# Graph layers on one core: one-hot packs stored with the chunk innermost, and the weighted one-hots in three bf16 parts

### Which function is being tuned?

```python
# N = 3125 nodes, 100000 directed edges (src, dst), 32 per node on average, 128 features
edge_index = stack([src, dst])
x = layernorm(x + L0(x, edge_index))            # complex layer, run twice:
#   nbrs = (neighbours sorted by node).reshape(N, 32 or 33 each); out = w0*h + sum_k w[1+k] * h[nbrs[:, k]]
x = layernorm(x + L1(x, edge_index))            # h[row] * norm summed over col: segment_sum, relu, layernorm
x = layernorm(x + L2(x, edge_index))            # segment_max of h[src] - h[dst], then two small MLPs
# L3: every edge carries a drawn float32 weight
degree = segment_sum(ew, row) + 1
norm = degree[row]**-0.5 * ew * degree[col]**-0.5
out = segment_sum((x @ W)[col] * norm[:, None], row)
x = layernorm(x + out)
```

### What was edited?

- All packs change their layout from (chunk, column) to (column, chunk): the six chunks of a pack lie beside each other. The row of constants `iota_bf` is replaced by `each_value`, in which each constant stands six times. The matmuls read their weights and columns with a step of six elements.
- In the last layer the low one-hots and the weighted ones become bf16: the edge weights are split in three bf16 parts on DVE ahead of the packs, one DVE multiply writes the three products of a pack (3 x 450), and each chunk takes three bf16 matmuls with the same weights (`low`) in place of one float32 matmul.
- The split of the first layer's features moves from POOL to PE and ACT: PE subtracts the parts so far with the negated identity, ACT rounds.
- The second layer's gather of whole rows waits for the last one-hot.
- The two FFN weights share a tile that holds a pack before; they are loaded after the last build of the second layer.

```diff
-        iota_bf = sb("iota_bf", [P, P], BF16)
+        each_value = sb("each_value", [P, P, PACK], BF16)
+        neg_ident = sb("neg_ident", [P, P], BF16)
...
         def pack(memory):
 
-            return (memory[:, 0:PL].rearrange("p (c f) -> p c f", c=PACK),
-                    memory[:, PL:PL + PC].rearrange("p (c f) -> p c f", c=PACK))
+            return (memory[:, 0:PL].rearrange("p (f c) -> p f c", c=PACK),
+                    memory[:, PL:PL + PC].rearrange("p (f c) -> p f c", c=PACK))
...
         def weighted_pack(m, a):
-            return (m[:, a:a + WLOW].rearrange("p (c f) -> p c f", c=PACK),
-                    m[:, a + WLOW:a + WLOW + WCODE].rearrange("p (c f) -> p c f", c=PACK),
-                    m[:, a + WLOW + WCODE:a + WLOW + WCODE + WCODE // 2].bitcast(BF16).rearrange("p (c f) -> p c f", c=PACK))
+            bits = m[:, a:a + WMEMORY].bitcast(BF16)
+            return (bits[:, 0:WLOW].rearrange("p (f c) -> p f c", c=PACK),
+                    bits[:, WLOW:WLOW + 3 * WCODE].rearrange("p (k f c) -> p k f c", k=3, c=PACK),
+                    bits[:, WLOW + 3 * WCODE:WLOW + 4 * WCODE].rearrange("p (o f c) -> p o f c", o=1, c=PACK))
...
+            sp.wait_ge(built_taken, 2 * RG * RS)
+            sp.dma_start(w_ffn1, ffn1_w).then_inc(loaded["ffn"], 16)
...
-            for j in range(-(-T // 2)):
-                a, b = 2 * j, min(2 * j + 2, T)
-                whole = stage_pair[:, a:b, :]
-                high, mid, low = (part[:, a:b, :] for part in split_pair)
-                pool.wait_ge(a_taken, AJ["pair", j] + 1)
-                split(pool.tensor_copy(high, whole))
-                split(pool.tensor_tensor(whole, whole, high, ALU.subtract))
-                split(pool.tensor_copy(mid, whole))
-                pool.tensor_tensor(low, whole, mid, ALU.subtract).then_inc(split_done, 1)
...
+            pool.wait_ge(pack_ready[OH - 1], 2 * (2 * RG * RS // OH))
             gather_whole_rows(0)
...
+            for j, part in pair_parts:
+                b = a_bank(("pair", j, part))
...
+                                   start=False, stop=part == 0)
+                    for above in range(part):
+                        mm = pe.matmul(o, neg_ident[:, :], split_pair[above][:, t, :], start=False, stop=above == part - 1)
...
                 for c in range(PACK):
-                    mm = pe.matmul(bank[4 + i % CBANKS][:, c * CT:(c + 1) * CT], packs[i % OH][0][0:CE, c, :],
-                                   packs[i % OH][1][0:CE, c, :], start=True, stop=True)
+                    mm = pe.matmul(bank[4 + i % CBANKS][:, c * CT:(c + 1) * CT], packs[i % OH][0][0:CE, :, c],
+                                   packs[i % OH][1][0:CE, :, c], start=True, stop=True)
...
                 for c in range(PACK):
-                    mm = pe.matmul(bank[4 + n % CBANKS][:, c * CT:(c + 1) * CT], low[0:CE, c, :], code[0:CE, c, :],
-                                   start=True, stop=True)
+                    for k in range(3):
+                        mm = pe.matmul(bank[4 + n % CBANKS][:, c * CT:(c + 1) * CT], low[0:CE, :, c], code[0:CE, k, :, c],
+                                       start=k == 0, stop=k == 2)
...
-            each_low = iota_bf[0:CE, :].rearrange("p (o c) -> p o c", o=1).to_broadcast((CE, PACK, P))
-            each_code = iota_bf[0:CE, 0:CT].rearrange("p (o c) -> p o c", o=1).to_broadcast((CE, PACK, CT))
+            each_low, each_code = each_value[0:CE, :, :], each_value[0:CE, 0:CT, :]
...
-                    v = v[0:CE, own].rearrange("p (c o) -> p c o", o=1).to_broadcast((CE, PACK, width))
+                    v = v[0:CE, own].rearrange("p (o c) -> p o c", o=1).to_broadcast((CE, width, PACK))
                     dve.tensor_tensor(out_ap[0:CE, :, :], v, each, ALU.is_equal).then_inc(pack_ready[u], 1)
...
-                dve.tensor_tensor(code[0:CE, :, :], found[0:CE, :, :], values(weights_turned[kind], CT), ALU.mult)\
-                    .then_inc(wcode_ready[n % WRING], 1)
+                parts = weight_parts[kind][0:CE, :, own].rearrange("p k (o c) -> p k o c", o=1)
+                dve.tensor_tensor(code[0:CE, :, :, :], found[0:CE, :, :, :].to_broadcast((CE, 3, CT, PACK)),
+                                  parts.to_broadcast((CE, 3, CT, PACK)), ALU.mult).then_inc(wcode_ready[n % WRING], 1)
...
+            for kind in range(2):
+                dve.wait_ge(a_taken, AJ[f"w{kind}", -(-MT // 4) - 1] + 1)
+                high, mid, low = (weight_parts[kind][0:CE, k, :] for k in range(3))
+                rest = weights_turned[kind][0:CE, :]
+                step(dve.tensor_copy(high, rest))
+                step(dve.tensor_tensor(rest, rest, high, ALU.subtract))
+                step(dve.tensor_copy(mid, rest))
+                step(dve.tensor_tensor(low, rest, mid, ALU.subtract))
```

More of the change, by code:

```diff
@@ L85 @@
 NVEC = 23
+PAIR_JOBS = -(-T // 2)
 WP = 12
@@ L159, in gnn_kernel @@
         w_upd = sb("w_upd", [P, 2, P])
-        w_ffn1 = sb("w_ffn1", [P, FFN])
-        w_ffn2 = sb("w_ffn2", [P, FFN // P, P])
+        w_ffn = sb("w_ffn", [P, 2 * FFN])
+        w_ffn1 = w_ffn[:, 0:FFN]
+        w_ffn2 = w_ffn[:, FFN:2 * FFN].rearrange("p (c f) -> p c f", c=FFN // P)
         wt_all = sb("wt_all", [P, 5, P])
@@ L208, in gnn_kernel @@
                       for i in range(2)]
-        stage_pair = shared[:, 0:2 * NP].rearrange("p (t f) -> p t f", f=2 * P)
         split_pair = [flat(r).bitcast(BF16).rearrange("p (t f) -> p t f", f=2 * P) for r in (R1, R2, R3)]
@@ L243, in gnn_kernel @@
         PL, PC = PACK * P, PACK * CT
-        pack_extra = sb("pack_extra", [P, PL + PC], BF16)
         def pack(memory):
-            return (memory[:, 0:PL].rearrange("p (c f) -> p c f", c=PACK),
-                    memory[:, PL:PL + PC].rearrange("p (c f) -> p c f", c=PACK))
+            return (memory[:, 0:PL].rearrange("p (f c) -> p f c", c=PACK),
+                    memory[:, PL:PL + PC].rearrange("p (f c) -> p f c", c=PACK))
         packs0 = [pack(oh_memory[:, u * (PL + PC):(u + 1) * (PL + PC)]) for u in range(OH)]
         packs1 = [pack(m.bitcast(BF16)) for m in (flat(coef[0]), flat(coef[1]), flat(wt_all), flat(looked_up))]
-        packs1 += [pack(pack_extra[:, :])]
+        packs1 += [pack(w_ffn[:, :].bitcast(BF16))]
         turned0 = (low_turned, code_turned)
@@ L260, in gnn_kernel @@
                         for i in range(2)]
-        W0_AT, STAGE1_AT, W1_AT, STAGE0_AT = 4 * HALF, 6 * HALF, 6 * HALF + MW, 6 * SF - MW
-        weights_turned = [sort_memory[:, a:a + CHUNKS0] for a in (W0_AT, W1_AT)]
+        PARTS_AT = [4 * HALF, 7 * HALF]
+        STAGE0_AT, STAGE1_AT = 6 * SF - MW, PARTS_AT[1]
+        weight_parts = [sort_memory[:, a:a + 3 * HALF].bitcast(BF16).rearrange("p (k n) -> p k n", k=3) for a in PARTS_AT]
+        weights_turned = [shared[:, a:a + CHUNKS0] for a in (8192, 8192 + CHUNKS0)]
         weights_stage = [sort_memory[:, a:a + MW] for a in (STAGE0_AT, STAGE1_AT)]
-        assert W1_AT + CHUNKS0 <= 6 * SF and STAGE0_AT >= STAGE1_AT + MW and STAGE0_AT >= 5 * SF
+        assert 8192 + 2 * CHUNKS0 <= RC * T and STAGE0_AT >= STAGE1_AT + MW and STAGE0_AT >= 5 * SF
+        assert PARTS_AT[1] + 3 * HALF <= 6 * SF
         WLOW, WCODE = PACK * P, PACK * CT
+        WMEMORY = (WLOW + 4 * WCODE) // 2
         def weighted_pack(m, a):
-            return (m[:, a:a + WLOW].rearrange("p (c f) -> p c f", c=PACK),
-                    m[:, a + WLOW:a + WLOW + WCODE].rearrange("p (c f) -> p c f", c=PACK),
-                    m[:, a + WLOW + WCODE:a + WLOW + WCODE + WCODE // 2].bitcast(BF16).rearrange("p (c f) -> p c f", c=PACK))
-        wpacks = [weighted_pack(flat(m), a) for m in (R1, R3) for a in (0, WLOW + WCODE + WCODE // 2)]
+            bits = m[:, a:a + WMEMORY].bitcast(BF16)
+            return (bits[:, 0:WLOW].rearrange("p (f c) -> p f c", c=PACK),
+                    bits[:, WLOW:WLOW + 3 * WCODE].rearrange("p (k f c) -> p k f c", k=3, c=PACK),
+                    bits[:, WLOW + 3 * WCODE:WLOW + 4 * WCODE].rearrange("p (o f c) -> p o f c", o=1, c=PACK))
+        wpacks = [weighted_pack(flat(m), a) for m in (R1, R3) for a in (0, WMEMORY)]
         weighted_cols = [shared[:, i * T * WRC:(i + 1) * T * WRC].rearrange("p (t r) -> p t r", t=T) for i in range(2)]
@@ L284, in gnn_kernel @@
         ajobs += [(k, g) for g in range(G) for k in ("h1r", "h1i")]
-        ajobs += [("pair", j) for j in range(-(-T // 2))]
+        pair_parts = [(k - part, part) for k in range(PAIR_JOBS + 2) for part in range(3) if 0 <= k - part < PAIR_JOBS]
+        ajobs += [("pair", j, part) for j, part in pair_parts]
         ajobs += [(k, j) for k in ("low", "code") for j in range(-(-MT // 4))]
@@ L314, in grows @@
             return buf[:, 4 * g:4 * g + GW[g] // P, :]
-        loaded = {k: sem(f"loaded_{k}") for k in ("edges", "x", "weights", "vectors", "t")}
+        loaded = {k: sem(f"loaded_{k}") for k in ("edges", "x", "weights", "vectors", "t", "ffn")}
         x_zeroed = sem("x_zeroed")
```

(56 more changed lines are left out.)

### What does the profiler show before the change?

How to read it: one execution, slowest core, us unless ns; L and a number is a source line. 1 busy time by engine, 2 the same in 40 slices (tenths; PEclk the granted TensorE clock), 3 DMA queues, 4 the chain that set the end, 5 groups by cost and what they waited for, 6 DMA issues and landing times.

```text
span 3417.5 us, 39425 instructions
## 1 busy us (share of the span) xinstructions
PE 2131.6 (62%) x13469; PEld 1645.9 (48%) x13469; DVE 2778.4 (81%) x4173; ACT 638.3 (19%) x1150; POOL 1266.2 (37%) x1094
## 2 busy tenths in 40 slices
PE   4000699999957626333333333333585999999996
PEld 3000355555523314323222322222355999999996
DVE  8999999324999954888887888897438899989998
ACT  2000333200034401111111111111121222223221
POOL 4200300230009923777777777777540000003000
PEclk8555699997989965555555555555685999989998
DMA  1000121141400002555555555555400000001000
GB/s 47 0 0 13 60 102 68 44 167 46 170 7 14 0 19 72 150 155 148 150 151 152 149 147 150 148 147 153 98 25 0 1 1 1 1 1 40 1 1 20
DMA packets 158386, 240.99 MB, mean 71 GB/s; under 512 B 68579, under 2 KB 85621, under 8 KB 155822
## 3 DMA queue, kind: packets, MB, share of 16 engines
q10 hardware_dynamic: 59328, 108.03, 9.9%
q0 software_dynamic: 32832, 60.12, 7.6%
q1 hardware_dynamic: 66093, 71.03, 6.2%
HBM read 154.90 MB, written 84.17 MB: 70 GB/s over the span
## 4 chain that ended last, share of the span: by engine, by line
PE 38%; POOL 25%; DVE 21%; issue 12%; DMA 3%; ACT 0%; DVEq 0%; POOLq 0%; SPq 0%; ACTq 0%
POOL shared L607 19%; PE bank L1017 13%; PE bank L1024 8%; PE bank L769 6%; POOL T L634 6%; DVE sort_memory L1396 3%; DVE sort_memory L1397 3%; PE bank L772 3%; DMA shared<-table,idx 2%; PE bank L690 1%; PE bank L692 1%; PE bank L745 1%; DMA idx<-m_dram 1%; DVE sort_memory L1383 1%; DVE sort_memory L1371 1%
## 5 line engine op out<-in xcount | busy, mean ns | idle before, releaser
L607 POOL DMA_INDIRECT shared<-table,idx x816 | 823.5, 1009 | 350.2 <-issue 242.0
L852 PE MATMUL bank<-ident,shared 128*128 128x128 f32 x816 | 227.5, 434 | 679.4 <-DMA shared<-table,idx 679.4
L634 POOL DMA_INDIRECT T<-row_scan,last_row x50 | 221.6, 4433 | 876.4 <-DMA row_scan<-T 861.8
L1017 PEld LDWEIGHTS bank<-R 99*128 99x128 f32 x4200 | 543.0, 201 | 6.0 <-issue 3.3
L1017 PE MATMUL bank<-R 99*128 99x75 f32 x4200 | 533.3, 281 | 5.2 <-DVE R L1794 3.1
L852 PEld LDWEIGHTS bank<-ident,shared 128*128 128x128 f32 x816 | 146.1, 217 | 760.6 <-DMA shared<-table,idx 756.3
L1575 DVE TENSOR_TENSOR_SCAN shared<-shared,bank 128x512 f32<-128x512 f32 x204 | 261.1, 1280 | 185.5 <-PE bank L852 125.9
L1024 PE MATMUL bank<-shared,R 128*128 128x216 f32 (+1 forms) x1500 | 338.6, 356 | 0.0
L1791 DVE TENSOR_TENSOR R<-sort_memory,iota_bf 99x768 f32<-99x768 bf16 x350 | 334.1, 954 | 0.0
L1180 ACT ACTIVATE shared<-bank 128x512 f32<-128x512 f32 x204 | 121.8, 597 | 962.5 <-PE bank L860 953.5
L1256 ACT ACTIVATE shared<-bank 128x450 f32<-128x450 f32 x350 | 197.2, 563 | 550.3 <-PE bank L1017 550.3
(11 more groups left out here) (344 smaller groups left out, 2837.7 us busy)
## 6 DMA issues: line engine op xcount, KB each, us to landing
shared<-restart_max ACTq DMA_DIRECT2D x208, 256.0 KB, 3.7
scan<-shared ACTq DMA_DIRECT2D x204, 256.0 KB, 3.4
shared<-count_dram SPq DMA_DIRECT2D x10, 2812.5 KB, 9.9
count_dram<-shared SPq DMA_DIRECT2D x7, 2812.5 KB, 8.2
shared<-table,idx POOLq DMA_INDIRECT x816, 3.3
idx<-m_dram SPq DMA_DIRECT2D x204, 2.0 KB
T<-keep_rows SPq DMA_DIRECT2D x2, 1575.0 KB, 6.7
row_scan<-T SPq DMA_DIRECT2D x12, 256.0 KB, 3.1
```

The costliest lines, as they stand in the source:

```text
L607: pool.indirect_dma_start(rows[:, s, j, :], None, table_dram, bass.IndirectOffsetOnAxis(ap=idx[s][:, j:j + 1], axis=0))\
L634: pool.indirect_dma_start(whole_rows[:, t, :], None, row_scan, bass.IndirectOffsetOnAxis(ap=last_row[:, t:t + 1], axis=0))\
L852: mm = pe.transpose(bank[s][:, j:512:4], rows[:, s, j, :], ident[:, :])
L1017: mm = pe.matmul(bank[4 + n % CBANKS][:, c * CT:(c + 1) * CT], low[0:CE, c, :], code[0:CE, c, :], start=True, stop=True)
```

### How fast was the old version?

| | |
|---|---|
| median of 3 runs | 3417.42 us (3415.71 to 3417.44) |
| span of the profiled execution | 3417.5 us |
| busy PE / DVE / ACT / POOL | 62% / 81% / 19% / 37% |
| first layer's builds and sums, 400 to 550 us | PE 150.00, DVE 142.75 us busy, granted clock 1.00 |
| second layer with builds, 1000 to 1150 us | PE 104.84, DVE 150.00, POOL 120.06 us busy, granted clock 1.00 |
| last layer, 2800 to 3100 us | PE 297.28, DVE 275.88 us busy, granted clock 0.97 |
| last layer, chain that ended last | `L1017 x24` begins at 2801.32, 2826.54 and 2851.76 us: 25.22 us for a group of 12 packs |
| POOL line 634 (gather of whole rows), 860 to 1290 us | 25 instructions, 189.8 us; the first 167.11 us, each later one 0.94 us and 0.30 us apart |
| DVE sort, min and max of 512 float32 | 250 each, 729 and 752 ns |

### Did it help?

Slower: a run takes 6.6% more time than it did.

| | before | after |
|---|---|---|
| median | 3417.43 us | 3647.28 us (3636.76 to 3654.86, 4 runs) |
| ratio | | 1.0657, 95% interval 1.061 to 1.0704 |
| span of the profiled execution | 3417.5 us | 3635.0 us |
| busy PE / DVE | 2131.6 / 2778.4 us | 2523.9 / 2429.8 us |

The account below looks back on a forecast made before the run. PE was taken to bound the first and last layers, DVE the second until PE's 1.0 us binds. The terms +10 - 70 - 132 - 5 made about -200 us: 3215 us predicted, range 3120 to 3340.

Parts of the forecast that it names:

- forecast to save 132 us: Last layer: about 0.4 us saved on each of 350 packs, 140 us, less 8 us for splitting the weights.
- DVE takes half as long per element on bf16 operands that lie beside each other: DVE pack builds: neighbouring bf16 operands halve about 1.0 ns per element; last layer's writes take about 1.55 us a pack.
- Eighteen bf16 matmuls of the last layer at some 50 ns, 1.7 us a pack: Last layer on PE: builds take 0.9 us, sums stay at 0.8, so 1.7 us a pack instead of 2.10.
- Splitting the weights costs 8 us: Last layer: splitting the weights takes 8 us off the 140 us saved there.
- The first layer loses some 10 us, as PE is full there: First layer: faster DVE gains nothing; slightly slower matmul reads at step six cost some 10 us over 175 packs.
- The second layer gains 70 us, as DVE is its limit: Second layer: PE's own 1.0 us binds instead of 1.41 us a pack; 170 packs save about 70 us.
- The gather's wait costs almost nothing, as DVE's one-hots starve it anyway: Second layer: the first gather ended only with the one-hots, so the wait costs almost nothing; its 31 us tail stays.
- Taking the split off POOL frees the sort, 5 us: Sort: POOL's split no longer runs beside it, saving perhaps 5 us.
- The named way to the other side: Build matmuls in all three layers: 12-byte reads take about 85 ns instead of 40, about 3490 us; slower given 0.10.

### Why was the prediction wrong?

The main cause: TensorE reads the 75 moving columns of each build matmul at a step of six bf16 elements, 12 bytes. That takes a bf16 build matmul from 37 ns in the kernel before to 105 ns, and the last layer, forecast to save 132 us, lost 232. With the same packs, the same number of matmuls and the same DVE work, but columns and weights read at step one (which mixes the chunks up, so it shows the price of the read and no usable kernel), it took 3098 us instead of 3647, 9.7% less than the kernel before; with only the columns put at step one it took 3124 us, with only the weights 3612 us.

Point by point:

- *DVE takes half as long per element on bf16 operands that lie beside each other.* Right. The comparison of 768 went from 0.95 to 0.55 us and that of 450 from 0.63 to 0.39, so the 318 more elements cost 0.16 us instead of 0.32; a pack's three instructions of the last layer take 1.54 us where DVE is the limit, forecast 1.55. The Trainium skill, VectorE: DVE Perf Modes, section "What auto-detection actually checks", asks for 16-bit tensors with step one, and the traces agree.
- *Eighteen bf16 matmuls of the last layer at some 50 ns, 1.7 us a pack.* This is the step that failed. The 50 ns came from no measurement of a strided read. The eighteen take 1.89 us, 105 ns each, and a pack 2.67 us at full clock (32.07 us for 12) instead of the 2.10 us of before: 0.57 us a pack lost where 0.4 was to be gained. The columns alone make it so: 102 to 103 ns at step six, 71 ns at step four, 36 to 41 ns at step two, 34 to 41 ns at step one, all with weights at step one. 75 columns at step six span 900 bytes, at step four 600: 0.114 and 0.118 ns per byte spanned. At that price step two would take 35 ns, about what a matmul takes anyway.
- *The clock.* The forecast had no term for it. The granted clock of the last layer, away from its start and its middle, was 1.00 before (2700 to 3000 us) and 0.87 after (2662 to 3062 us). The builds take as long at either level (252 of them in 26.80 us at a granted clock of 0.50, 106 ns each), but the sums between them take 1.55 us instead of 0.74. Twelve packs then take up to 36.2 us instead of 32.07; added up over the 25 groups of twelve that can be followed in the chain, about 48 us. The half-clock start of the layer goes the other way: its first 14 packs took 26.8 us of builds instead of 36.1, 9 us won. With columns at step one, two or four the clock of the settled stretch was 1.00. Why it falls at step six in the last layer, when PE has no idle time there, and not in the first layer, where the same columns left it at 1.00, stays open.
- *Splitting the weights costs 8 us.* Right: the eight DVE instructions run from 2592.65 to 2600.78 us, ahead of the first pack. So the last layer adds up to 192 us for the 336 packs behind the first 14, 48 for the clock and 8 for the split, less 9 for the start: 239 us, 7 more than the 232 measured; those 7 were not traced.
- *The first layer loses some 10 us, as PE is full there.* Right in kind, too small: 150 packs with sums beside them take 1.78 us instead of 1.37, 62 us lost. The first 25 have no sums beside them and take 0.77 instead of 1.41 us each, as DVE writes them faster: 16 us won. The layer lost 45.5 us.
- *The second layer gains 70 us, as DVE is its limit.* Right in kind, it gained 31 us: PE became the limit at 1.21 us a pack and not at 1.0, as the six builds alone take 0.63 us of it.
- *The gather's wait costs almost nothing, as DVE's one-hots starve it anyway.* True only of the old one-hots. Before, DVE ran them back to back and the first gather instruction lasted 167 us. Now DVE waits 0.34 us a pack for PE, and with the wait taken out of the kernel after, the 25 gathers are through within 32 us in the middle of the one-hots; the kernel then took 3622.5 instead of 3647.3 us. The wait keeps a tail of gathering that had become avoidable.
- *Taking the split off POOL frees the sort, 5 us.* The sort ended 31.1 us earlier, six times the forecast. While POOL was splitting (47 to 112 us), DVE's 512-wide minimum took 0.98 and its maximum 1.65 us; in the kernel after both take 0.69, and so they do in the kernel before from 120 us on, when POOL is idle. The sort's 250 of them took 200.7 us before and 172.3 after. No run moved the split alone, so the cause is read from the two traces.
- *The named way to the other side.* That reading 12 bytes apart slows the builds was foreseen as a rival, with 85 ns a matmul, 2.3 us a pack and 3490 us, given one chance in ten. It was the case that came, still too mild by 20 ns a matmul, and it blamed weights and columns alike, where the columns carry nearly all. No build of the kernel before reads a strided column, so its trace held no price for one.

The sort's release looks like this, the kernel before and then the kernel after, at the same place of the timeline:

```profile
60.37 0.98 DVE L1396 TENSOR_TENSOR sort_memory<-sort_memory 128x512 f32<-128x512 f32 x1
...
60.89 1.48 POOL L584 TENSOR_TENSOR R<-shared,R 128x512 bf16<-128x512 f32 x1
...
61.27 1.64 DVE L1397 TENSOR_TENSOR sort_memory<-sort_memory 128x512 f32<-128x512 f32 x1
```

```profile
60.84 0.69 DVE L1392 TENSOR_TENSOR sort_memory<-sort_memory 128x512 f32<-128x512 f32 x1
...
61.45 0.69 DVE L1393 TENSOR_TENSOR sort_memory<-sort_memory 128x512 f32<-128x512 f32 x1
```

### What carries over to other kernels?

A layout that lets one engine write at double rate is read by another: price the reader before the writer's gain is counted. Here 12 bytes between moving bf16 columns nearly tripled a small matmul (37 to 105 ns), while 4 bytes cost nothing that could be measured (six builds in 0.21 to 0.23 us). A sequencing wait is worth trying again without it whenever the engine that made it harmless gets faster.

### What did the runs show of the hardware?

- Moving bf16 columns: a matmul of 75 takes 34 to 41 ns at steps one and two, 71 ns at step four, 102 to 106 ns at step six, and the last at a granted clock of 0.50 as at 1.00. The Trainium skill, Advanced Engine Details and Errata, section "SBUF Cachelines", says that SBUF is read in lines of 16 bytes and that two hits in a line are enough to hide its latency. The growth with distance fits lines; as an estimate, with that page's 16 bytes and the 0.116 ns a byte measured here, a line costs about 1.9 ns. The second part does not hold here: step four has two columns in each line and takes 71 ns, and the measurement decides.
- Weights at the same step of six cost little: 46 against 34 to 41 ns a matmul with the columns at step one, 105 against 102 ns with the columns at step six.
- A gather issued by POOL starved behind back-to-back DVE instructions of two SBUF operands and not behind the same ones with gaps. With weights and columns at step one DVE had no gap in the last layer, and the first gather there lasted 204 us (first line). With only the columns at step one, so that DVE waits 0.36 us for PE once in a few packs, it lasted 3.6 us (second line), and in the second layer 0.97 us beside a DVE that paused 0.34 us in every pack:

```profile
2817.60 204.07 POOL L621 DMA_INDIRECT T<-row_scan,last_row  x1 [437.17 <-DMA row_scan<-T]
```

```profile
2856.73 3.58 POOL L621 DMA_INDIRECT T<-row_scan,last_row  x1 [463.25 <-DMA row_scan<-T]
```

The Trainium skill, SBUF — State Buffer, section "Who interferes with whom", has it that two-operand DVE instructions contend only with reads of GpSimd, and infers that a gather's descriptors are spared. During the 167 us in the kernel before and these 204 us DVE ran nothing but such instructions, and the gather was held up until they ended; the measurement decides.
